# Half of the first adjacency tile loaded first, three row chunks alternating for four pairs, x in nine groups scaled on ScalarE

## The diff under test

The first tile of adj is fetched ahead of x2 and x by its first half; the first two tiles are taken in halves. x and x2 come in nine groups, of 2, 2 and then seven times 4 tiles. Units 0 to 11 alternate between chunks 0, 1 and 2, units 12 to 27 between chunks 0 and 1; chunk 2 accumulates in banks 4 and 5, and its merge and that of chunk 1 move to bank 6. The scale is made on ScalarE by a logarithm and an exponential, the shift on VectorE. The warm-up is 17 matmuls instead of 25. The weights for later come in three transfers at other units, and the first loads for the sensitivities three units later.

```diff
-    XG = [(0, 4), (4, 8), (8, 12), (12, 16), (16, 24), (24, 32)]
-    XG_OF = [next(i for i, (a, b) in enumerate(XG) if a <= g * CT < b) for g in range(NC)]
+    XG = [(0, U1), (U1, CT)] + [(c * CT, (c + 1) * CT) for c in range(1, NC)]
+    NG, XS = len(XG), 5
+    XG_OF = [next(i for i, (a, b) in enumerate(XG) if a <= p * U1 < b) for p in range(NU1)]
...
+    def sens_at(positions, first=3):
+
+        return {NU1 * (g + 1) + positions[s] + (first if g == 0 else 0): (g, s) for g, s in SENS_UNITS}
...
-    FRONT = 3 * NU1 // 4
-    ORDER = [(n % 2, n // 2) for n in range(2 * FRONT)] + [(c, p) for c in range(2) for p in range(FRONT, NU1)]
-    ORDER += [(c, p) for c in range(2, NC) for p in range(NU1)]
+    FRONT3, FRONT = NU1 // 4, 3 * NU1 // 4
+    ORDER = [(n % 3, n // 3) for n in range(3 * FRONT3)] + [(c, p) for p in range(FRONT3, FRONT) for c in range(2)]
+    ORDER += [(c, p) for c in range(2) for p in range(FRONT, NU1)] + [(2, p) for p in range(FRONT3, NU1)]
+    ORDER += [(c, p) for c in range(3, NC) for p in range(NU1)]
     HEAD = 1
-    HALVED = 1
-    WARM = 25
+    HALVED = 2
+    WARM = 17
     ENDS = {c + 1: ORDER.index((c, NU1 - 1)) + 1 for c in range(NC)}
-    BASE = {c: {1: ENDS[1], 2: ENDS[2] + 6}.get(c, NU1 * c) for c in range(1, NC)}
+    BASE = {c: {1: ENDS[1], 2: ENDS[2] + 6, 3: ENDS[3] + 4}.get(c, NU1 * c) for c in range(1, NC)}
...
+        MAIN[2] = (bank[4], bank[5])
+
+        def merge_bank(c):
+
+            return bank[6 if c < 3 else 4]
...
-            LOAD_AT, STORE_AT = sens_at((7, 11, 16)), sens_at((18, 24, 29))
-            load_x(0)
-            load_x2(0)
-            X_AT, X2_AT = {1: 1, 4: 2, 6: 3, 9: 4, 15: 5}, {3: 1, 5: 2, 7: 3, 10: 4, 17: 5}
+            LOAD_AT, STORE_AT = sens_at((7, 11, 16)), sens_at((18, 24, 29), 0)
+            X_AT = {2: 1, 3: 2, 8: 3, 11: 4, 14: 5, 17: 6, 20: 7, 22: 8}
+            X2_AT = {2: 1, 4: 2, 9: 3, 12: 4, 15: 5, 18: 6, 21: 7, 23: 8}
+            WP1_AT = {19: 0, 24: 1}
...
+                        if n == 0:
+                            load_x2(0)
+                            load_x(0)
...
+            def x_scale(g):
+                s = slice(*XG[g])
+                if g == 0:
+                    act.wait_ge(eps_set, 1)
+                act.wait_ge(x_stat, XG[g][1])
+                act.activation(rs_v[:, s], mv[:, s, 1], ACT.Ln, bias=cb[:, 2:3]).then_inc(rs1_ready, 1)
+                act.wait_ge(rs1_ready, 2 * g + 1)
+                act.activation(rs_y[:, s], rs_v[:, s], ACT.Exp, scale=-0.5).then_inc(rs1_ready, 1)
...
+                a, b = XG[g]
+                if g >= 2:
+                    act.wait_ge(nmr1_ready, g - 1)
+                if g >= 5:
+
                     act.wait_ge(x1lo_r, g - 3)
-                for k in range(CT if g else 0):
-                    t = g * CT + k
-                    act.activation(hT[:, g % 4, k * D:(k + 1) * D], XU[:, t, :], ACT.Identity, bias=nmr[:, t:t + 1],
+                for t in range(a, b) if g >= 2 else ():
+                    act.activation(normed(t, t + 1), XU[:, t, :], ACT.Identity, bias=nmr[:, t:t + 1],
                                    scale=rs_y[:, t:t + 1]).then_inc(x1n_r, 1)
-                act.wait_ge(x1n_r, CT * (g + 1))
-                act.activation(xhi[0][:, g * CT:(g + 1) * CT, :], hT[:, g % 4, :], ACT.Copy).then_inc(x1hi_r, 1)
+                act.wait_ge(x1n_r, b)
+                act.activation(xhi[0][:, a:b, :], normed(a, b), ACT.Copy).then_inc(x1hi_r, 1)
...
-            X2_HIGH_AT, X1_HIGH_AT = {2: 1, 5: 2, 8: 3, 12: 4, 14: 5}, {3: 1, 7: 2, 10: 3, 13: 4, 15: 5}
-            LATE_HIGH_AT = {21: 6, 23: 7}
+            X_SCALE_AT = {2: 1, 6: 2, 10: 3, 13: 4, 16: 5, 19: 6, 22: 7, 24: 8}
+            X2_HIGH_AT = {2: 1, 6: 2, 10: 3, 13: 4, 16: 5, 19: 6, 22: 7, 24: 8}
+            X1_HIGH_AT = {3: 1, 7: 2, 11: 3, 14: 4, 17: 5, 20: 6, 23: 7, 25: 8}
             x2_high(0)
-            for n in range(HALVED):
+            hi_start(0)
+            x_scale(0)
+            hi_rest(0)
+            x1_high(0)
+            for n in range(1, HALVED):
                 hi_start(n)
                 hi_rest(n)
-            x1_high(0)
-            for n in range(NU1):
-                if n >= HALVED:
-                    hi(n)
-                if n in X2_HIGH_AT:
-                    x2_high(X2_HIGH_AT[n])
-                if n in X1_HIGH_AT:
-                    x1_high(X1_HIGH_AT[n])
-            for c in range(1, NC):
+            for c in range(NC):
...
+            def x_shift(g):
+                s = slice(*XG[g])
+                dve.wait_ge(rs1_ready, 2 * g + 2)
+                dve.scalar_tensor_tensor(out=nmr[:, s], in0=mv[:, s, 0], scalar=-1.0, in1=rs_y[:, s],
+                                         op0=ALU.mult, op1=ALU.mult).then_inc(nmr1_ready, 1)
+
+            def x_norm(g):
+                dve.wait_ge(rs1_ready, 2 * g + 2)
+                for t in range(*XG[g]):
+                    dve.tensor_scalar(normed(t, t + 1), XU[:, t, :], mv[:, t, 0:1], rs_y[:, t:t + 1],
+                                      ALU.subtract, ALU.mult).then_inc(x1n_r, 1)
...
+            X_STATS_AT = {5: 2, 9: 3, 12: 4, 15: 5, 18: 6, 21: 7, 23: 8}
+            X_SHIFT_AT = {6: 2, 10: 3, 13: 4, 16: 5, 19: 6, 22: 7, 24: 8}
+            lo_start(0)
             x_stats(0)
+            x_norm(0)
+            lo_rest(0)
+            dve.wait_ge(x1hi_r, 1)
+            dve.tensor_tensor(xlo[0][:, 0:U1, :], normed(0, U1).rearrange("p (t d) -> p t d", t=U1),
+                              xhi[0][:, 0:U1, :].bitcast(f32), ALU.subtract).then_inc(x1lo_r, 1)
+            for n in range(1, HALVED):
+                lo_start(n)
+                lo_rest(n)
+            x_stats(1)
...
-                    pe.wait_ge((x1lo_r, x2lo_r)[b], p // 2 + 1)
+                    pe.wait_ge((x1lo_r, x2lo_r)[b], XG_OF[p] + 1)
```

More of the change, by code:

```diff
@@ L59, in build_program @@
     SENS_UNITS = [(g, s) for g in range(NS) for s in range(len(SENS[g]))]
-    def sens_at(positions):
-        return {NU1 * (g + 1) + positions[s]: (g, s) for g, s in SENS_UNITS}
+    def sens_at(positions, first=3):
+        return {NU1 * (g + 1) + positions[s] + (first if g == 0 else 0): (g, s) for g, s in SENS_UNITS}
     COUNT_FROM, COUNT_STEP = 16, 4
     LATE = CT * (NC - 4)
-    FRONT = 3 * NU1 // 4
-    ORDER = [(n % 2, n // 2) for n in range(2 * FRONT)] + [(c, p) for c in range(2) for p in range(FRONT, NU1)]
-    ORDER += [(c, p) for c in range(2, NC) for p in range(NU1)]
+    FRONT3, FRONT = NU1 // 4, 3 * NU1 // 4
+    ORDER = [(n % 3, n // 3) for n in range(3 * FRONT3)] + [(c, p) for p in range(FRONT3, FRONT) for c in range(2)]
+    ORDER += [(c, p) for c in range(2) for p in range(FRONT, NU1)] + [(2, p) for p in range(FRONT3, NU1)]
+    ORDER += [(c, p) for c in range(3, NC) for p in range(NU1)]
     HEAD = 1
-    HALVED = 1
-    WARM = 25
+    HALVED = 2
+    WARM = 17
     ENDS = {c + 1: ORDER.index((c, NU1 - 1)) + 1 for c in range(NC)}
-    BASE = {c: {1: ENDS[1], 2: ENDS[2] + 6}.get(c, NU1 * c) for c in range(1, NC)}
+    BASE = {c: {1: ENDS[1], 2: ENDS[2] + 6, 3: ENDS[3] + 4}.get(c, NU1 * c) for c in range(1, NC)}
     LAYERS = {BASE[c] + p: (c, i) for c in range(1, NC) for i, p in enumerate((2, 5, 8))}
@@ L130, in build_program @@
         mhalf = sb("mhalf", [P, 1])
-        cb = sb("cb", [P, 2])
+        cb = sb("cb", [P, 3])
         rsum = sb("rsum", [P, CT])
@@ L253, in build_program, with normed @@
         MAIN = [(bank[6], bank[7]) if c % 2 == 0 else (bank[0], bank[1]) for c in range(NC)]
+        MAIN[2] = (bank[4], bank[5])
+        def merge_bank(c):
+            return bank[6 if c < 3 else 4]
+        hflat = hT[:, :, :].rearrange("p k c -> p (k c)")
+        def normed(a, b):
+            return hflat[:, a % NU1 * D:((b - 1) % NU1 + 1) * D]
         mhi = [mparts[:, b, :] for b in range(2)]
@@ L259, in build_program @@
         wp_in, rw_in = sem("wp_loaded"), sem("rows_loaded")
-        x_in_s = [sem(f"x_loaded{i}") for i in range(len(XG))]
-        x2_in_s = [sem(f"x2_loaded{i}") for i in range(len(XG))]
+        x_in_s = [sem(f"x_loaded{i}") for i in range(XS)]
+        x2_in_s = [sem(f"x2_loaded{i}") for i in range(XS)]
         adj_in = [sem(f"adj_in{s}") for s in range(A1)]
@@ L270, in build_program @@
         x2hi_r, x2lo_r, x1n_r, x1hi_r, x1lo_r = sem("x2hi"), sem("x2lo"), sem("x1_norm"), sem("x1hi"), sem("x1lo")
+        eps_set = sem("eps_set")
         nmr1_ready, x_stat, rs1_ready = sem("nmr1_ready"), sem("x_stat"), sem("rs1_ready")
@@ L313, in load_x @@
                 a, b = XG[i]
-                sp.dma_start(XU[:, a:b, :], x_v[:, a:b, :]).then_inc(x_in_s[i], 16)
+                sp.dma_start(XU[:, a:b, :], x_v[:, a:b, :]).then_inc(x_in_s[i % XS], 16)
             def load_x2(i):
                 a, b = XG[i]
-                sp.dma_start(VM[:, a:b, :], x2_v[:, a:b, :]).then_inc(x2_in_s[i], 16)
+                sp.dma_start(VM[:, a:b, :], x2_v[:, a:b, :]).then_inc(x2_in_s[i % XS], 16)
             def load_sens(g, s):
```

(116 more changed lines are left out.)

## What the kernel has to compute

```
x = x + gnn0(layernorm(x), x2, adj, adj, ...)   # the part that the change touches
x = x + ffn(layernorm(x))                       # top half of the tokens by a router
x = x + (adj_weights @ (layernorm(x) @ W + B))  # weights from 1/adj, zero at and above the cutoff
x = x + moe(layernorm(x))                       # 8 experts, 2 of them per token

def gnn0(x1, x2, G1, G2, ...):
    # for each branch: h = (2 + eps) * (a @ x), then three layers h = relu(h @ W[i].T + b[i])
    out1 = conv(x1, G1, ...); out2 = conv(x2, G2, ...)
    return concatenate((out1, out2), axis=1) @ Wm.T + bm

def layernorm(x): return (x - mean(x)) / sqrt(var(x) + 1e-5)
```

## Baseline

| what | value |
|---|---|
| time, median of 3 runs | 558.16 us (558.05 to 559.08) |
| the profiled execution's own time | 559.04 us |
| its span, slowest core (core 1) | 557.3 us |
| spans of cores 0 to 7 | 553.4, 557.3, 553.0, 557.1, 553.6, 557.1, 554.2, 555.9 us |
| granted clock, mean | 1.000, core 3 0.997 |
| TensorE matmul busy | 547.5 us, 98% |
| VectorE, ScalarE, GpSimd busy | 407.9, 346.1, 186.8 us |
| chain of waits, by engine | PE 77%, DVE 7%, ACT 5%, DMA 4%, POOL 3% |

### Profiler output for the unedited kernel

How to read it: one execution, slowest core, us unless ns; L and a number is a source line. 1 busy time by engine, 2 the same in 40 slices (tenths; PEclk the granted TensorE clock), 3 DMA queues, 4 the chain that set the end, 5 groups by cost and what they waited for, 6 DMA issues and landing times.

```text
span 557.3 us, 7163 instructions; the slowest of 8 cores (553.0 to 557.3 us)
## 1 busy us (share of the span) xinstructions
PE 547.5 (98%) x2478; PEld 435.5 (78%) x2478; DVE 407.9 (73%) x776; ACT 346.1 (62%) x510; POOL 186.8 (34%) x175
## 2 busy tenths in 40 slices
PE   8899999999999999999999999999999999999997
PEld 4588878888887888888888888888866665889876
DVE  5565649967778888868786696766559878646897
ACT  3667558866766757756764864455326765728763
POOL 2476659211006032011222110421202341425784
PEclk9999999999999999999999999999999999999999
DMA  8888986898673988996998778795049800950000
GB/s 209 287 298 266 238 309 234 311 311 278 208 277 118 305 281 244 294 326 175 305 297 274 248 275 282 238 270 187 1 144 321 290 1 1 244 210 1 2 1 20
DMA packets 37317, 119.55 MB, mean 215 GB/s; under 512 B 4000, under 2 KB 4768, under 8 KB 37152
## 3 DMA queue, kind: packets, MB, share of 16 engines
q1 hardware_dynamic: 37280, 119.08, 67.3%
HBM read 102.03 MB, written 17.04 MB: 214 GB/s over the span
## 4 chain that ended last, share of the span: by engine, by line
PE 77%; DVE 7%; ACT 5%; DMA 4%; POOL 3%; issue 2%; SPq 1%; ACTq 0%; DVEq 0%; POOLq 0%
PE bank L1334 22%; PE bank L1336 21%; PE bank L1335 21%; PE bank L1417 4%; PE bank L1384 3%; PE bank L1518 3%; DMA raw<-adj_tiles_dram 2%; DMA VM<-x_dram 2%; ACT hT L597 2%; DVE alo L886 1%; ACT ahi L606 1%; PE bank L1374 1%; POOL rs_y L436 1%; DVE XU L1185 1%; DVE hlo L1261 1%
## 5 line engine op out<-in xcount | busy, mean ns | idle before, releaser
L886 DVE TENSOR_TENSOR alo<-raw,ahi 128x1024 fp32r<-128x1024 f32 x127 | 167.0, 1323 | 97.3 <-ACT ahi L606 96.8
L1334 PE MATMUL bank<-ahi,xhi 128*128 128x512 f32 x512 | 202.2, 395 | 3.9 <-DVE alo L886 3.5
L606 ACT ACTIVATE ahi<-raw 128x1024 fp32r<-128x1024 f32 x127 | 133.4, 1056 | 114.5 <-PE bank L1336 105.9
L1335 PE MATMUL bank<-alo,xhi 128*128 128x512 f32 x512 | 199.5, 390 | 0.0
L1336 PE MATMUL bank<-ahi,xlo 128*128 128x512 f32 x512 | 199.4, 389 | 0.0
L1334 PEld LDWEIGHTS bank<-ahi,xhi 128*128 128x128 f32 x512 | 96.1, 188 | 27.1 <-DVE alo L886 5.6
L1336 PEld LDWEIGHTS bank<-ahi,xlo 128*128 128x128 f32 x512 | 96.1, 188 | 20.5
L1335 PEld LDWEIGHTS bank<-alo,xhi 128*128 128x128 f32 x512 | 96.2, 188 | 20.3 <-issue 0.7
L492 POOL TENSOR_SCALAR rs_v<-mv 128x4 f32<-128x4 f32 x7 | 4.2, 607 | 151.4 <-DVE mv L936 151.4
L516 POOL TENSOR_TENSOR phi<-stage,cp 128x512 fp32r<-128x512 f32 x16 | 21.8, 1365 | 86.6 <-DMA stage<-moe_w_dram 86.6
L579 POOL TENSOR_TENSOR hlo<-hfull,hhi 128x512 fp32r<-128x512 f32 (+1 forms) x24 | 31.1, 1325 | 9.6 <-ACT hhi L796 9.6
(11 more groups left out here) (247 smaller groups left out, 814.8 us busy)
## 6 DMA issues: line engine op xcount, KB each, us to landing
raw<-adj_tiles_dram SPq DMA_DIRECT2D x127, 512.0 KB, 6.6
sens<-adj_tiles_dram SPq DMA_DIRECT2D x16, 512.0 KB, 7.3
sens_dram<-sens SPq DMA_DIRECT2D x16, 512.0 KB, 8.9
wt<-sens_dram SPq DMA_DIRECT2D x8, 1024.0 KB, 11.3
stage<-moe_w_dram SPq DMA_DIRECT2D x16, 256.0 KB, 6.5
parts_dram<-phi SPq DMA_DIRECT2D x16, 256.0 KB, 6.8
parts_dram<-plo SPq DMA_DIRECT2D x16, 256.0 KB, 7.7
w1hi<-parts_dram SPq DMA_DIRECT2D x4, 512.0 KB, 20.6
```

The costliest lines, as they stand in the source:

```text
L606: act.activation(ahi[n % R1][:, :], raw[n % A1][:, :], ACT.Copy).then_inc(hi_ready, 1)
L886: dve.tensor_tensor(alo[n % R1][:, :], raw[n % A1][:, :], ahi[n % R1][:, :].bitcast(f32), ALU.subtract).then_inc(lo_ready, 1)
L1334: pe.matmul(dst, whi, mhi, start=start, stop=False)
L1335: pe.matmul(dst, whi, mlo, start=False, stop=False)
```

## Measured

The edit hardly moved the run time (+0.47%).

The changed kernel takes 561.89 us (median of 6 runs, 560.05 to 562.73) against 558.63 us before in the same comparison: a ratio of 1.0047, interval 1.0034 to 1.0061. It is slower by 3.3 us where 3.5 us faster was forecast. The ratios here are those on record; they are not the plain quotients of the medians, which would be 1.0058 here. A few executions of some kernels show one die at a lower granted clock and take some per cent longer; all medians and ratios here leave them out.

A forecast was written before the change was run, and what follows sets the result against it. TensorE, busy without a break after 75 us, was taken as the bound, so only its losses at the start count: start 1 us plus gaps 2.5 us = 3.5 us; 558.2 - 3.5 = 554.7 us, range 552.8 to 557.4.

The forecast's parts named there:

- TensorE is busy without a break after the first 75 us, so that only the start can move the end.: After 75 us: matmuls nearly the same; only the late first matmul and the gaps behind it can move the end.
- The start moves up by about 1 us.: First real matmul, at 9.64 us on core 1, comes about 1 us earlier, less than eight dropped warm-up matmuls allow.
- the forecast wait for the second half tile behind x's statistics: At the start: the second half tile, split on VectorE behind x's statistics, limits the start's gain to about 1 us.
- Of the 3.5 us of gaps 2.5 go.: Behind core 1's first matmuls: TensorE waits 3.5 us in five pieces for adjacency tiles' low halves; 2.5 us vanish.
- The reservation that x's third group, needed by the seventh unit and made behind the eighth's high half, can come about 1 us late: At the seventh unit: x's third group, normalised only behind the eighth unit's high half, can arrive about 1 us late.
- Fewer bytes ahead of the first tiles.: At the start: 256 KB of x and x2 needed instead of 512; transfers up to the second tile shrink about a sixth.
- The strongest way to slower: late tiles, longer idleness, a fallen clock, about 560 us.: Earlier start meets late tiles, TensorE idles, its clock falls; with new gaps of 2 us or more, about 560 us.
- Slower by over 0.2%: Whole kernel: outcome slower than before, chance 0.08, against 0.82 for faster by over 0.2% and 0.10 for within 0.2%.

The follow-up runs named there:

- the hold alone: Kernel before with only the first sensitivity group's loads, logarithms and weights three units later, its stores left: 558.98 us, ratio 1.0001.

## Review

### Why the prediction was wrong

The main cause of the slowdown is a DMA queue that is held by three stores. The work goes in units, one 512 KB tile of adjacency each. The change moves the first group of sensitivities (loads, logarithms, exponentials) three units later and leaves its stores where they were. So the one queue that also fetches adjacency tiles stands for up to 11 us at a store, and 24 to 26 us at the three together on every core, where it stood for 0.5 us at most before. Tiles come late, and behind them, on five cores, the low parts for the layers of the first chunks (512 rows each). There TensorE idles 0.6 to 2.9 us at 116 to 130 us, and on two of these cores the clock falls to a mean of 0.83 and 0.84 over the ten us that follow. With those loads and that work back at their old units the kernel took 559.54 us instead of 561.89 (ratios to before 1.0012 and 1.0047); with only the three stores handed to ScalarE's queue it took 558.84 us (1.0005). Either repair removes all but a remainder of 0.05 to 0.12%.

That explains 2 to 3 of the 7.2 us between the forecast (554.7 us) and the result (561.89 us). With a repair the kernel is back at the time before and not 3.5 us under it: the better start reached the best cores and hardly the slowest. With the queue repaired the best core ended at 550.9 us in both cases instead of 553.2 us before, the slowest at 557.5 or 556.3 us instead of 557.0 us (medians over the executions, same chip).

Point by point:

- *TensorE is busy without a break after the first 75 us, so that only the start can move the end.* This step failed. It was nearly true of the kernel before (no wait over 0.8 us behind 60 us) and was carried over to the new one, though the change shifts work and not the stores that wait for it, as the diff shows. The distance between the step that makes the weights and their store fell from five or six units to two or three. From its first product for chunk 1's layers to the merge of chunk 4, 134.1 us when nothing waits, TensorE took 3.8 us more on core 2 and 5.1 us more on core 4, and nothing more before the change.
- *The start moves up by about 1 us.* It held. The first product came at 6.5 to 8.0 us on the eight cores instead of 9.2 to 10.4, and the forecast wait for the second half tile behind x's statistics took 1.1 to 1.7 us of it back: 0.7 us are left between the slowest core before (first product at 9.64 us) and the slowest after (7.37 us and a wait of 1.58 us).
- *Of the 3.5 us of gaps 2.5 go.* This term failed on the slow cores, and with it the forecast's gain. Core 2, the slowest, still had 3.4 us of them (1.22 + 0.72 + 1.50), beside 3.5 us on core 1 before; the best cores had none. TensorE reached chunk 1's layers 1.0 us earlier than before on the slowest core and 2.4 us earlier on the best. The reservation that x's third group, needed by the seventh unit and made behind the eighth's high half, can come about 1 us late was right as a mechanism and small as a size: 0.9 to 1.5 us for x on five cores and 0.4 to 0.7 us for x2 on four of them. Taking that group one unit earlier gained 1.2 us by the medians, 1.6 us by the ratios.
- *Fewer bytes ahead of the first tiles.* True, but the cores of a pair seem to share what they draw on. From 10 to 26 us cores 0 and 1 moved 326 and 300 GB/s before and 281 and 331 after; cores 2 and 3 322 and 304, then 276 and 328: nearly the same sum, more unevenly split, and of each of these pairs the core with less ends later. Loading 576 KB less of x2 gained about 1.7 us more, so transfers do cost time there; that the split itself sets the end is argued from these rows and not shown. The Trainium skill, "HBM Reference", "Specifications (TRN2)", says that the two cores of a pair share the bandwidth of their memory, about 358 GB/s each with both streaming. The traces fit a shared sum but show 604 to 626 GB/s for these pairs, below twice that figure.
- *The strongest way to slower: late tiles, longer idleness, a fallen clock, about 560 us.* Late tiles, idleness and a fallen clock did come, but at the layers around 130 us and by a held queue, not by an earlier start; that the time came near the number given for it is luck. Slower by over 0.2%, in whatever way, had been given a chance of 0.08.

What stays open: the hold alone did no harm in the kernel before (558.98 us, ratio 1.0001), though ScalarE waited 6.0 to 11.8 us for tiles on five cores. With the group of the kernel before placed to the layers as in the changed kernel it took 561.24 us (1.0036) and had new waits of 0.3 to 1.0 us at the layers on three cores, but its slowest cores had lost their time elsewhere. With the changed kernel's layers and no store that held the queue, one core still waited 0.7 us there, and three did with x's third group made earlier. That the layers' place is what turns the hold into a loss is therefore possible and not shown; the changed kernel's earlier start and tighter transfers may have their share. Open too is why the time exceeds the slowest span by more: 1.7 us before (median), 1.9 us after, 2.5 us with x's third group made one unit earlier, 3.0 us with 576 KB less of x2 besides. There the slowest span shrank by 3.1 us (557.5 to 554.4 us, medians), and the ratio of 0.9954 shows 2.6 us of it.

### What to carry to other kernels

When a change moves a piece of work in a kernel with one in-order DMA queue, list every DMA in that queue that waits for this work, and keep its distance in units at least as large as the queue's lead over the arithmetic (five or six units were enough here, two or three made the queue stand), or give the waiting transfer a queue of its own; the price is paid by whatever stands behind it. A hold of 22 to 24 us was free in one kernel, and one of 24 to 26 us cost about 2 us in another, so look at what stands behind it, and do not go by its length. When the slowest core decides, judge a smoother start on the core that gets the least of the shared transfers, not on the best.

### What the runs showed of the hardware that was not expected

- Of the changed kernel, 110 to 140 us: an idle stretch of 1.88 us of TensorE was followed by ten us at a mean granted clock of 0.83 (core 2) and one of 2.27 us by 0.84 (core 4). Behind 1.43 us on core 7 and behind gaps of 0.6 to 0.7 us on cores 0 and 5 the mean stayed at 1.00.
- With fewer bytes ahead of the first tiles on all cores, the sum of each pair from 10 to 26 us stayed within 4% (621 to 630 GB/s before, 604 to 621 after). With the changed kernel one core of each of the pairs 0/1, 2/3 and 6/7 ended at 550.6 to 551.5 us and the other at 557.0 to 559.9 us.
